# Sparse cross-attention: place of the scores on TensorE, columns of negated maxima, order of ScalarE's copies and Relu passes

## The diff under test

TensorE issues the scores of tile s + 2 between the second and third group of values of step s, not at the head of the next step. The negated maxima have four columns, not two, and the negation waits for the exponential four tiles back. ScalarE does the third and fourth copy of turned weights ahead of the two Relu passes, not behind them.

```diff
--- before.py
+++ after.py
@@ -815,7 +815,7 @@
         P = c.sb(st, "P", [128, 2, K])
         PT = c.sb(st, "PT", [128, 2, NC, 128])
         top = c.sb(st, "top", [128, 3, TOPK])
-        mneg = c.sb(st, "mneg", [128, 2])
+        mneg = c.sb(st, "mneg", [128, 4])
         above = c.sb(st, "above", [128, 2])
         below = c.sb(st, "below", [128, 2])
         sides = c.sb(st, "sides", [128, K])
@@ -972,9 +972,8 @@
                 for n in range(BLOCKS):
                     project(0, n)
                 scores(0)
+                scores(1)
                 for s in range(T + 3):
-                    if s + 1 < T:
-                        scores(s + 1)
                     t = s - 3
                     if t in summed:
                         sums(*summed[t], t - 1)
@@ -988,8 +987,13 @@
                     if t >= 0:
                         turn(t, 2)
                         turn(t, 3)
-                        for q in range(4):
-                            values(t, q)
+                        values(t, 0)
+                        values(t, 1)
+                    if s + 2 < T:
+                        scores(s + 2)
+                    if t >= 0:
+                        values(t, 2)
+                        values(t, 3)
                 turn_u(T - 1)
                 for g in range(PARTS):
                     sums(NT - 1, g, T)
@@ -1015,7 +1019,7 @@
                     act.wait_ge(max_ready, t + 1 + ONE)
                     if t >= 2:
                         act.wait_ge(p_ready, t - 1 + ONE)
-                    act.activation(EX[:, t % 2, :], SS[:, t % 3, 0:K], ACT.Exp, bias=mneg[:, t % 2:t % 2 + 1]
+                    act.activation(EX[:, t % 2, :], SS[:, t % 3, 0:K], ACT.Exp, bias=mneg[:, t % 4:t % 4 + 1]
                                    ).then_inc(exp_done, 1)
 
                 def count_sides(t):
@@ -1081,11 +1085,11 @@
                     if s >= 3:
                         copy_weights(s - 3, 0)
                         copy_weights(s - 3, 1)
-                    if 0 <= s - 2 < T:
-                        mark(s - 2)
                     if s >= 3:
                         copy_weights(s - 3, 2)
                         copy_weights(s - 3, 3)
+                    if 0 <= s - 2 < T:
+                        mark(s - 2)
                     if 0 <= s - 1 < T:
                         exps(s - 1)
                     if s >= 4:
@@ -1195,9 +1199,9 @@
 
                 def negate(t):
                     dve.wait_ge(listed_early, EARLY * t + 1 + ONE)
-                    if t >= 2:
-                        dve.wait_ge(exp_done, t - 1 + ONE)
-                    dve.tensor_scalar(mneg[:, t % 2:t % 2 + 1], top[:, t % 3, 0:1], -1.0, None, ALU.mult
+                    if t >= 4:
+                        dve.wait_ge(exp_done, t - 3 + ONE)
+                    dve.tensor_scalar(mneg[:, t % 4:t % 4 + 1], top[:, t % 3, 0:1], -1.0, None, ALU.mult
                                       ).then_inc(max_ready, 1)
 
                 def count_above(t):
```

## The program it belongs to

```python
def _L3_xattn_ref(x, knowledge_embeddings, Wq, bq, Wk, bk, Wv, bv, Wo, bo):
    ...
    scores = jnp.einsum('bhsd,bhnd->bhsn', Q, K) / SCALE
    k = min(TOP_K, N)                                   # TOP_K = 32, N = 1601
    topk_scores, topk_indices = jax.lax.top_k(scores, k)
    sparse_weights = jax.nn.softmax(topk_scores, axis=-1)
    sel_V = jnp.take_along_axis(V[:, :, None, :, :], topk_indices[..., None], axis=3)
    context = jnp.einsum('bhsk,bhskd->bhsd', sparse_weights, sel_V)
    context = context.transpose(0, 2, 1, 3).reshape(B, S, D_MODEL)
    return context @ Wo.T + bo
```

## Where the time went without the edit

| what | us |
|---|---|
| time, median of three runs (lowest to highest) | 4362.37 (4357.18 to 4365.47) |
| the profiled execution's own time | 4360.0 |
| its span | 4358.3 |
| busy in the span: PE / DVE / ACT / POOL | 3497.7 / 3281.8 / 2749.1 / 1438.7 |

### Its profile

One profiled execution on the slowest core, in us unless ns is written; L12 is line 12 of the kernel. 1 busy time (PEld: TensorE's weight loads), 2 busy tenths in 40 slices (PEclk: granted clock), 3 DMA queues, 4 the chain that ended last, 5 costly groups with the idle time before them and its releaser, 6 DMA issues. The chain is left out here.

```text
span 4358.3 us, 71374 instructions
## 1 busy us (share of the span) xinstructions
PE 3497.7 (80%) x25855; PEld 2833.5 (65%) x25855; DVE 3281.8 (75%) x5582; ACT 2749.1 (63%) x4270; POOL 1438.7 (33%) x1185
## 2 busy tenths in 40 slices
PE   5435749999999788999999885777777777777787
PEld 3334337999999566999999852555555555555676
DVE  4675877777777624877787656999999999999744
ACT  3112616666666444666666533998899988998832
POOL 0000503111210201211121013776776767766510
PEclk9555859999999898999999987999999999999998
DMA  8744011101110121111110001000000000000000
GB/s 274 108 57 110 4 41 39 38 31 39 39 31 16 24 64 36 39 31 31 39 38 24 19 10 41 16 16 16 31 16 16 16 16 31 16 16 8 1 23 19
DMA packets 186346, 161.34 MB, mean 37 GB/s; under 512 B 7996, under 2 KB 174092, under 8 KB 185996
## 3 DMA queue, kind: packets, MB, share of 16 engines
q1 hardware_dynamic: 182604, 142.83, 12.4%
q10 hardware_dynamic: 3392, 13.93, 0.9%
HBM read 127.36 MB, written 20.20 MB: 34 GB/s over the span
## 5 line engine op out<-in xcount | busy, mean ns | idle before, releaser
L559 PEld LDWEIGHTS psU<-ctxN,ST 128*128 128x128 f32 x6656 | 852.5, 191 | 98.4 <-issue 39.7
L559 PE MATMUL psU<-ctxN,ST 128*128 128x129 f32 x6656 | 866.8, 275 | 20.7 <-issue 20.7
L645 ACT ACTIVATE ST<-ST 128x512 f32<-128x512 f32 (+1 forms) x832 | 513.3, 625 | 165.8 <-DVE ST L747 161.6
L1184 DVE MAX8 top<-pairs 128x8 f32<-128x1602 f32 (+1 forms) x384 | 587.6, 1536 | 0.0
L1139 POOL TENSOR_TENSOR P<-P,EX 128x1601 f32<-128x1601 f32 x128 | 459.8, 3592 | 385.3 <-ACT P L1042 385.3
L947 PE MATMUL psU<-ctxN,PT 128*128 128x129 f32 (+1 forms) x3328 | 439.8, 286 | 158.3 <-ACT PT L1050 158.3
L747 DVE TENSOR_TENSOR ST<-ST,psB 128x512 f32<-128x512 f32 (+1 forms) x832 | 556.3, 677 | 2.8 <-PE psB L578 2.7
L733 DVE TENSOR_TENSOR psA<-psA,ST 128x512 f32<-128x512 f32 x640 | 446.6, 698 | 138.0 <-ACT ST L637 70.5
L947 PEld LDWEIGHTS psU<-ctxN,PT 128*128 128x128 f32 (+1 forms) x3328 | 407.7, 199 | 178.4 <-ACT PT L1050 178.4
L547 PE MATMUL psS<-statL,ctxH 128*128 128x512 f32 x832 | 394.3, 474 | 3.9 <-ACT ST L640 1.9
L925 PE MATMUL psS<-KT,stat 128*128 128x512 f32 (+1 forms) x1024 | 378.6, 512 | 16.8 <-DVE maxes L1162 16.0
(11 more groups left out here) (509 smaller groups left out, 6734.8 us busy)
## 6 DMA issues: line engine op xcount, KB each, us to landing
ctxN<-in_ctx SPq DMA_DIRECT2D x48, 768.0 KB
ahead_ctxT<-ctxT_scratch SPq DMA_DIRECT2D x32, 800.5 KB, 4.3
ctxT_scratch<-trn ACTq DMA_DIRECT2D x16, 800.5 KB
ctxT<-ctxT_scratch SPq DMA_DIRECT2D x16, 800.5 KB, 6.1
nat<-in_ctx SPq DMA_DIRECT2D x16, 768.0 KB
dist_scratch<-dd SPq DMA_DIRECT2D x8, 800.5 KB
skewed<-in_ctx SPq DMA_DIRECT2D x8, 768.0 KB
ctx_late<-in_ctx SPq DMA_DIRECT2D x8, 768.0 KB
```

What stands on the lines that cost most here:

```text
L559: last = pe.matmul(psU[:, q, 0:D + 1], ST[0:n, i % SLOTS, q * 128:q * 128 + 128], ctxN[0:n, j, k, 0:D + 1], start=(k == 0 and q % 2 == 0), ...
L645: act.activation(ST[0:n, i % SLOTS, :], ST[0:n, i % SLOTS, :], ACT.Exp).then_inc(exp_done, 1)
L1184: dve.max(top_t[:, 8 * n:8 * n + 8], own).then_inc(listed_early if n < 2 else listed_late, 1)
```

## Expected

VectorE and ScalarE, both about 90% full, were taken to bound the tile, ScalarE at 10.6 us after. (11.32 - 10.6) x 128 = 92 us less, plus 10, gave about 82 us off: 4280 us, range 4242 to 4328.

## On the chip

Change in run time: -1.5%.

| | before | after |
|---|---|---|
| median, us (lowest to highest, 4 runs each) | 4359.77 (4356.76 to 4365.47) | 4294.31 (4292.69 to 4297.9) |
| ratio, 95% interval | | 0.9849 (0.9832 to 0.9867) |
| span of the profiled execution, us | 4358.3 | 4291.7 |
| start of the first and of the last of the 128 copies of the scores, us | 2671.0, 4094.1 | 2670.4, 4020.6 |
| one tile, mean of the 127 intervals between these starts, us | 11.21 | 10.63 |

The change takes 65.5 us off, 1.5%. The spans differ by 66.6 us: the 127 intervals give 1423.1 - 1350.2 = 72.9 us, the first copy starts 0.5 us earlier, and behind the last copy 6.9 us are given back. The first four intervals, in which the pipeline fills, are the same in both (33.6 and 33.5 us in all). Over the other 123 the mean is 11.30 us before and 10.70 us after.

A forecast was written before the change was run, and what follows sets the result against it.

The forecast's parts named there:

- Two holds, and the tile falls towards the busier engine: Sparse cross-attention: VectorE's negation waits 0.98 us a tile, ScalarE's scores copy 0.96; both go, tile falls from 11.32 towards 10.3 us.
- The copies ahead of the Relu passes cost about 0.35 us a tile: ScalarE: third and fourth copies need the last turns, so it stands about 0.35 us a tile: 10.24 + 0.35 = 10.6 us.
- Output sums that wait for VectorE's addition, 10 us: Tiles with output sums: last turns wait behind VectorE's addition (61.8 us before); part reaches ScalarE, 10 us in all.
- The scores' new place is needed for the second wait: TensorE: scores start behind the first values, 2.8 us earlier, more than ScalarE's 0.96 us wait for them.
- From the tile to the kernel: Cross-attention stage: (11.32 - 10.6) x 128 = 92 us less, plus 10 for output sums, about 82 us off.
- The strongest way to the other side: Late Relu passes, GpSimd's product, turns and copies close a ring longer than 11.4 us: about 4385 us; chance of slower 0.05.

## Looking back

### Why the prediction was nearly right on the time, and which steps failed

The forecast was 4280 us (4242 to 4328); measured were 4294.31 us. The kernel became faster, by 65.5 us where about 82 were forecast.

**The main cause.** Before, a plain tile of this stage (no keys, no output sums) was closed by two rings of nearly the same length. A ring is a chain of waits that comes back to its start one tile later. One ran over TensorE and ScalarE: the scores stood behind the last values, those behind the last copies of turned weights, those behind the Relu passes, those behind the copy of the previous scores, 10.62 us round. The other ran over VectorE and ScalarE: the negated maximum needed the column of two tiles back and so waited for that exponential, VectorE came late with the reciprocal, and ScalarE's normalisation, copies, Relu passes and next exponential stood behind it, 10.70 us round. The change opens both. With four columns alone the plain tile went from 10.70 to 10.62 us and the kernel to 4326.36 us; with the scores between the values alone the tile stayed at 10.70 us and the kernel took 4375.82 us, no gain; with both it fell to ScalarE's own 9.94 us and the kernel to 4260.98 us. The two parts are worth 99 us together, while by themselves they are worth 33 us and a loss of 16. The third part, the copies of turned weights ahead of the Relu passes, takes 33.3 us of this back, and so the change as a whole comes to 65.5 us.

**Two holds, and the tile falls towards the busier engine.** The prediction named two waits as the holds, VectorE's negation for the exponential and ScalarE's copy of the scores for TensorE, 0.98 and 0.96 us a tile. They were the right ones, and both are gone after. That each was named as a hold of its own engine was not the whole mechanism: a hold is worth its length only when the other ring is open too. The prediction's time of the tile after was 10.24 us of ScalarE's work, 0.35 us for the copies and 10 us over 128 tiles for the output sums, 10.67 us. Measured were 10.70 us once the pipeline is full, but this closeness is in part luck. With both holds opened and the copies left behind the Relu passes the tile took 10.49 us in the mean and not 10.24, and the copies added 0.22 us in the mean and not 0.35. With the output sums, which cost less than was put down (below), these misses nearly cancel.

**The copies ahead of the Relu passes cost about 0.35 us a tile.** This step was right in sign and close in size. With the copies left behind the Relu passes the plain tile took 9.94 us, with the change 10.31 us, that is 0.37 us more, and the kernel 33.3 us more. It is not the cost of every tile, as the sum had it: tiles with keys gained hardly anything without it (10.89 against 10.94 us), for in them ScalarE stands 0.26 us for the turns in either order. Over all 127 intervals it is 26.5 us, 0.21 us a tile, where 0.35 us over 128 tiles would be 45 us. The trace after shows 0.26 us idle ahead of the last two copies and the loss of the overlap with the copies before. The attribution to this stand is read from the trace: the run that put the copies between the two Relu passes removed the stand but closed a third ring over GpSimd, and took 4280.53 us.

**Output sums that wait for VectorE's addition, 10 us.** This was too high. With VectorE no longer late, TensorE's wait for the addition fell from 61.8 to 13.8 us, and it reached ScalarE in two tiles only, where ScalarE stood 1.18 and 1.25 us ahead of the last two copies and not 0.26: about 2 us in all. The fear was right for two columns: with the copies ahead of the Relu passes as the only edit, ScalarE stood up to 2.98 us in such tiles and the kernel took 4457.45 us.

**The scores' new place is needed for the second wait.** This failed as a reading of the change as a whole. Without it, but with the copies ahead of the Relu passes, the kernel took 4302.28 us with the same plain tile of 10.31 us, which the runs can't tell from the change. Early copies let the values end early, and this opens the TensorE ring as well: ScalarE's wait for the scores is 0.2 us in all there, and was 115.6 us before. So two of the three parts of the change do the same thing, and the dearer one, the copies, was added on top.

**From the tile to the kernel.** The tile before was put at 11.32 us from one stretch of 300 us, and this was sound: once the pipeline is full it is 11.30 us. The gain of a tile was 0.59 us where 0.64 was forecast, and it was had in 123 intervals and not in 128, as the first four don't change: 72.9 us and not 82. The sum also lacked the end of the stage: 6.9 us are given back behind the last copy of the scores. Of these 4.3 us lie in the drain of the pipeline: from the last copy of the scores to ScalarE's next table load (ACT_TABLE_LOAD) are 53.1 us before and 57.4 us after, and in it ScalarE's copies of turned weights stand 10.6 us for the turns, up to 4.43 us at once, where they stood 3.5 us before. With four columns and the early scores, but the copies behind the Relu passes, the drain is 50.2 us. The cause of the other 2.7 us stays open.

**The strongest way to the other side,** a ring over the late Relu passes and GpSimd longer than 11.4 us, hardly came about in the change: the first Relu pass waits 4.0 us in all for GpSimd. These are nine waits, all in the one tile of eight in which GpSimd also forms the queries' product for the next batch (`stat`, 1.90 us). The ring exists, though: with the copies between the passes it held many plain tiles at 10.3 us. And a slower kernel was possible by another road: the copies ahead of the Relu passes alone, without the columns, took 4457.45 us.

Two floors are left close together: ScalarE's own work, 9.94 us in a plain tile, and VectorE's, 10.16 us from pass to pass without idle. On ScalarE one pass over 1601 elements took 1.62 to 1.63 us for the exponential and for the Relu passes alike. The Trainium skill (page "ScalarE: Activation LUTs", section "Rules for kernel authors") budgets about 0.3 us for each activation that takes its bias from a column of 128 values, as these do, and about 0.83 ns for each element; the estimate from it for 1601 elements is 1.63 us, and the trace agrees.

### What to carry to other kernels

In a loop pipelined by hand, write down the rings: follow each wait round until it comes back to itself one tile later, and add the durations. Where two rings have nearly the same length, opening one of them shows little of what the pair is worth (here a gain of 33 us and a loss of 16 us, against a gain of 99 us), so such parts must be tried together before one is thrown away. When the rings are open, look for parts of the change that open the same ring twice and drop the one that puts an engine behind a producer that hasn't finished: work of that engine which needs nothing, set in between, covers the producer's time.

### What the runs showed of the hardware

In these traces a short wait on ScalarE cost more than its idle time. Back to back, with the copies left behind the Relu passes, the Relu pass starts 0.96 us after the start of two copies that take 1.09 us in the record, so neighbours overlap by 0.13 us; where the engine has to wait, as in the kernel after, the idle 0.26 us come on top of that lost overlap, 0.39 us in all, and 0.37 us is what the plain tile lost.
